# Attention plus routed FFN: mask on TensorE, routing by max-of-eight, a tile table in three pieces

## The edit

The mask is no longer loaded for every group and put into PSUM by VectorE: it is built once as 0 or -2^100 in bf16, and TensorE adds it to the scores with one more product per batch. The routing takes VectorE's max of eight and its index search, each once per batch, in place of a chain of reductions and comparisons over the chunk. The statistics of the first layer norm are done two groups per stage in stages 0 to 2, and their powers on GpSimd in pairs. The tile table is made in three pieces in place of two (after 12, 20 and 32 batches), the third for 33 tiles on. The tiles are ordered so that groups 5 and 6 are complete at tile 64 (`T3`), and only group 7 waits for the last tile. The row transpose of `b_in` and several loads at the start change places.

```diff
-CA, CB = 2, 3
-GA, GF = CHUNKS[CA][1], CHUNKS[CB][1]
+CA, CB, CC = 2, 3, 4
+GA, GF, GC = CHUNKS[CA][1], CHUNKS[CB][1], CHUNKS[CC][1]
...
-T0 = GF * GB * K + E
+T0, T3 = GF * GB * K + E, GC * GB * K + E
...
-EARLY = 64
+EARLY = 66
...
             def load_window(g):
-                for to, of in ((mk, mask_d), (gs, gauss_d)):
-                    sp.dma_start(to[:, g % 2]..., of[GB * g:GB * (g + 1), :]...)
+                sp.dma_start(gs[:, g % 2]..., gauss_d[GB * g:GB * (g + 1), :]...)
...
             for t in range(T2, T):
                 if t == EARLY:
-                    for a in range(UY):
-                        wait(sp, s_yst[a], stored(T0, a))
-                if t >= EARLY and t % 2 == 0:
-                    load_y((t - EARLY) // 2)
+                    wait_stores(T0)
+                if t >= EARLY:
+                    load_y(t - EARLY)
                 load_tile(t)
...
-            sp.wait_ge(s_f, NG - GF)
-            store_out(0, NG - GF)
-            for a in range(UY):
-                sp.wait_ge(s_yst[a], stored(T, a))
-            for g in range(GF, NG):
+            sp.wait_ge(s_f, 3)
+            store_out(0, 3)
+            wait_stores(T3)
+            for g in range(GF, GC):
                 load_y(g)
             sp.wait_ge(s_f, GF)
-            store_out(NG - GF, GF)
-            for g in range(GF, NG):
-                sp.wait_ge(s_f, g + 1)
-                sp.wait_ge(s_sum, g - GF + 1)
-                store_out(g, g + 1)
+            store_out(3, GF)
+            wait_stores(T)
+            load_y(GC)
+            sp.wait_ge(s_f, GC)
+            store_out(GF, GC)
+            sp.wait_ge(s_f, NG)
+            sp.wait_ge(s_sum, 1)
+            store_out(GC, NG)
...
# GpSimd, order of its work
-            rstd1(5)
-            scatter(0, 0, 3)
+            scatter(0, 0, 4)
             rstd2(2)
-            scatter(0, 3, 5)
-            rstd1(6)
-            scatter(0, 5, 8)
+            scatter(0, 4, 8)
             scatter(1, 0, 1)
             rstd2(3)
-            scatter(1, 1, 3)
-            rstd1(7)
-            scatter(1, 3, 8)
+            scatter(1, 1, 6)
             rstd2(4)
-            scatter(2, 0, 6)
+            scatter(1, 6, 8)
+            scatter(2, 0, 3)
             rstd2(5)
-            scatter(2, 6, 8)
-            scatter(3, 0, 4)
+            scatter(2, 3, 8)
             rstd2(6)
...
# VectorE, one attention stage
-                v.copy_predicated(sv, mk[:, a], neg...).then_inc(q["msk"], 1)
-                dve.wait_ge(q["msk"], st + 1)
                 v.tensor_reduce(nmax[:, a, :], sv, AX, ALU.max, negate=True)
+                if st < 3:
+                    stats1(2 * st + 2)
+                if st in RANKS:
+                    place(RANKS[st])
                 if g2 >= 0:
                     norm2(g2)
-                if gn < NG:
-                    stats1(gn)
+                if st < 3:
+                    stats1(2 * st + 3)
...
+            def pick(c, b0=0, b1=2 * GB):
+                for b in range(b0, min(b1, (hi - lo) * GB)):
+                    ins = v.max(top[:, b, :], logits[:, GB * lo + b, :])
+                link(ins)
+            def find(c, b0=0, b1=2 * GB):
+                for b in range(b0, min(b1, (hi - lo) * GB)):
+                    ins = v.max_index(which[:, b, :], top[:, b, :], logits[:, GB * lo + b, :])
+                link(ins)
+            def mark(c):
+                link(v.tensor_tensor(oh[:, h, :, :], which[:, h, 0:K]..., each..., ALU.is_equal))
+                v.tensor_tensor(cnt[c][:, h, :], oh[:, h, 0, :], oh[:, h, 1, :], ALU.add)
+                v.tensor_tensor(md[:, n], top[:, h, 1], top[:, h, 0], ALU.subtract)
+                link(v.tensor_copy(rows[:, n, SECOND], which[:, h, 1]))
...
# VectorE, in the tile loop after tile u: add_bias(u-3), copy_wi(u+2), find_rows(u), and
-  u=2 route(4, 0, 6); 3 norm2(7), route(4, 6, 12); 4 plan_b(); 5 place(4), route(5, 0, 6)
-  6 route(5, 6, 12); 7 place(5); 8 plan_end(); 9 to 11 table ops; 13 spread(T1, T, 2)
+  u=2 pick(4); 3 norm2(7); 4 find(4); 5 mark(4); 6, 7 table ops of piece 2; 8 place(4)
+  9 pick(5), find(5); 10 plan_c(); 11 mark(5); 12 spread(T1, T2, 2); 15 place(5)
+  16 plan_end(); 17, 18 table ops of piece 3; 22 spread(T2, T, 3)
# VectorE, after the loop
-            while done < GF * GB * K:
+            while done < GC * GB * K:
                 combine(done)
                 done += 1
-            for g in range(GF, NG):   # add_y of three groups
+            # add_y of group GC alone
...
# TensorE
             def scores(g):
...
                 for b in range(GB):
-                    ins = mm(o, xnT[:, g % 2, b, :], Gs[:, b, :], start=True, stop=True)
+                    mm(o, ident_b[:, GB * g + b:GB * g + b + 1].to_broadcast([NB, P]), mask[:, :], start=True, stop=False)
+                    ins = mm(o, xnT[:, g % 2, b, :], Gs[:, b, :], start=False, stop=True)
...
# TensorE, in the tile loop
-  u=4 gate_tokens(7), gate(7), rank(4); 6 rank(5); 12 spread(T1, T, 2)
+  u=5 gate_tokens(7); 7 rank(4); 8 gate(7); 11 spread(T1, T2, 2); 14 rank(5); 21 spread(T2, T, 3)
```

More of the change, by code:

```diff
@@ L83, in build @@
         tri, ones_b = sb("tri", [P, P], BF16), sb("ones_b", [P, P], BF16)
-        neg = sb("neg", [P, 512])
-        mhalf = sb("mhalf", [P, GB])
-        revidx = sb("revidx", [P, E])
+        ident_b = sb("ident_b", [NB, NB], BF16)
+        mhalf = sb("mhalf", [P, 2 * GB])
+        each = sb("each", [P, E])
         ecap, etile = sb("ecap", [P, E]), sb("etile", [P, E])
@@ L121, in build @@
         idle_a = sb("idle_a", [1, 1])
-        r1, r2, r3 = (sb(n, [P, 2 * GB, E]) for n in ("r1", "r2", "r3"))
+        top, which = sb("top", [P, 2 * GB, E]), sb("which", [P, 2 * GB, E], U32)
         oh = sb("oh", [P, 2 * GB, K, E])
         cnt = [sb(f"cnt{c}", [P, (hi - lo) * GB + 1, E], BF16) for c, (lo, hi) in enumerate(CHUNKS)]
-        m1, m2, k1, k2 = (sb(n, [P, 2 * GB]) for n in ("m1", "m2", "k1", "k2"))
         md, th = sb("md", [P, NB]), sb("th", [P, NB])
@@ L131, in build @@
         slot = sb("slot", [P, NB, K], U32)
-        seen, scaled, full_b, ceil_b, ceil_f = (sb(n, [P, E]) for n in ("seen", "scaled", "full_b", "ceil_b", "ceil_f"))
+        seen, scaled, full_b, ceil_b, ceil_c, ceil_f = (
+            sb(n, [P, E]) for n in ("seen", "scaled", "full_b", "ceil_b", "ceil_c", "ceil_f"))
         fillf, filli = sb("fillf", [P, E]), sb("filli", [P, E], I32)
-        num, first = sb("num", [P, 4, E]), sb("first", [P, 4, E])
-        ends, off, step_ = sb("ends", [P, 4 * E]), sb("off", [P, 4 * E]), sb("step_", [P, 4 * E])
-        hop, hops = sb("hop", [P, 4 * E]), sb("hops", [P, 1])
+        num, first = sb("num", [P, KINDS, E]), sb("first", [P, KINDS, E])
+        ends, off, step_ = (sb(n, [P, KINDS * E]) for n in ("ends", "off", "step_"))
+        hop, hops = sb("hop", [P, KINDS * E]), sb("hops", [P, 1])
         tid, over, eid = sb("tid", [P, 1]), sb("over", [P, E - 1]), sb("eid", [P, 1])
@@ L241, in _ @@
             load_ctx(1)
+            sp.wait_ge(s_g, 1)
+            sp.dma_start(gauss_d, gauss[:, :]).then_inc(s_wst, 16)
+            load_x(2)
+            load_x(3)
             sp.dma_start(wg[:, :], w_gate).then_inc(s_wg, 16)
             sp.dma_start(bin_r[:, :], b_in.rearrange("e (c m) -> (e c) m", m=P)).then_inc(s_bin, 16)
[L244 to L247, removed]
+            sp.wait_ge(s_wst, 16)
             load_window(0)
-            load_x(2)
             load_window(1)
-            load_x(3)
             load_ctx(2)
             load_x(4)
+            load_x(5)
             load_ctx(3)
+            load_x(6)
+            load_x(7)
             load_window(2)
@@ L297, in _ @@
                 load_tile(t)
+            fill_tails()
+            sp.wait_ge(s_tab, table_of(T2))
             sp.wait_ge(s_dummy, 16)
@@ L430, in _ @@
                 store_y(t)
-            for gr in range(GF, NG):
-                add_parts(gr)
+            add_parts(GC)
         @block.scalar
@@ L509, in _ @@
             step(0)
+            step(1)
             act.wait_ge(s_bT, 1)
             sc.activation(binT[:, :], p_binT[:, 0:E * MC], ACT.Copy).then_inc(s_bTc, 1)
-            for st in range(1, NG):
+            for st in range(2, NG):
                 step(st)
@@ L553, in _ @@
             act.wait_ge(s_wt, 2)
-            for g in range(GF, NG):
[L555 to L561, removed]
+            act.wait_ge(s_yb[GC], 16)
+            for b in range(DB, GB):
+                n = GB * GC + b
+                ins = sc.activation(part[:, b, :], yb[:, GC % GF, K * b + 1, :], ACT.Copy, scale=wt[:, 1, n:n + 1])
+            ins.then_inc(s_ft, 1)
         @block.vector
@@ L641, in step @@
                 ins.then_inc(q["al"], 1)
-                if gn < NG:
-                    shift1(gn)
-                more(4)
+                if st == 5:
+                    plan_a()
+                    for i in range(4):
+                        table_op(1, i)
                 if g1 >= 0:
```

(165 more changed lines are left out.)

194 lines of the change are left out of this document (80 added, 114 removed).

## The program it belongs to

```python
# x, ctx: 32 batches of 128 x 128; E = 8 experts, K = 2 chosen per row, hidden width 512
q = layernorm(x)
score = einsum('nqh,hk,nlk->nql', q, W_a, ctx)
score = where((idx < max(p_t - 16, 0)) | (idx > min(p_t + 16, len)), -1e9, score)
align = softmax(score) * exp(-(idx - p_t) ** 2 / 128)
x = x + tanh(concat([align @ ctx, q]) @ W_c.T)
t = layernorm(x)
top_w, top_idx = top_k(t @ W_gate, 2)
w = softmax(top_w)
x = x + sum over the two chosen experts of w * (gelu(t @ W_in[e] + b_in[e]) @ W_out[e] + b_out[e])
```

## The kernel as it stood

| what | us |
|---|---|
| median of 3 runs (lowest, highest) | 274.98 (274.66, 275.68) |
| profiled execution's own time; its span | 272.81; 271.1 |
| busy: TensorE, VectorE, ScalarE, GpSimd | 215.9, 167.4, 155.0, 158.4 |
| first row load of the tile loop arrives, TensorE goes on | 92.27 |
| first up product of the tile loop | 93.42 |
| last bias addition of the tile loop ends | 245.88 |
| 14 to 92 us (attention): VectorE busy, TensorE busy | 66.34, 61.70 of 78 |

### Profiler output for the unedited kernel

How to read it: one execution, slowest core, us unless ns; L and a number is a source line. 1 busy time by engine, 2 the same in 40 slices (tenths; PEclk the granted TensorE clock), 3 DMA queues, 4 the chain that set the end, 5 groups by cost and what they waited for, 6 DMA issues and landing times.

```text
span 271.1 us, 7185 instructions
## 1 busy us (share of the span) xinstructions
PE 215.9 (80%) x1735; PEld 202.3 (75%) x1735; DVE 167.4 (62%) x681; ACT 155.0 (57%) x530; POOL 158.4 (58%) x185
## 2 busy tenths in 40 slices
PE   6688887886994588749999999999999999992000
PEld 4367875775883477749999999999999999991000
DVE  3366998989878648755744545444454546768260
ACT  2489855764564365316667676766767676670210
POOL 6111324677876737777777777777777555554020
PEclk9999997997799599989999999999999999998555
DMA  6364774945710342212344423233223872004670
GB/s 177 104 199 92 207 247 128 277 119 183 186 40 31 97 107 70 62 61 82 102 109 130 116 81 89 85 98 87 85 81 89 242 225 98 31 31 118 212 213 0
DMA packets 38024, 32.47 MB, mean 120 GB/s; under 512 B 4753, under 2 KB 32723, under 8 KB 37984
## 3 DMA queue, kind: packets, MB, share of 16 engines
q1 hardware_dynamic: 33664, 23.48, 31.5%
q0 software_dynamic: 4320, 8.53, 9.1%
HBM read 20.74 MB, written 11.70 MB: 120 GB/s over the span
## 4 chain that ended last, share of the span: by engine, by line
PE 53%; DVE 17%; POOL 8%; DMA 5%; issue 5%; ACT 5%; SPq 2%; DVEq 1%; ACTq 0%; POOLq 0%
PE bank L1039 23%; PE bank L1051 23%; POOL slots L384 4%; POOL rs L368 4%; PE bank L1032 3%; DVE xs L813 2%; DVE st L585 2%; DVE al L639 2%; DVE rows L611 2%; DMA yb<-eout 1%; DMA eout<-ys,dst 1%; DVE mv L589 1%; DMA bin_r<-in_b_in 1%; ACT ex L462 1%; DVE xs L617 1%
## 5 line engine op out<-in xcount | busy, mean ns | idle before, releaser
L529 ACT ACTIVATE hid<-bank,binT 128x128 f32<-128x128 f32 x284 | 81.5, 369 | 51.4 <-PE bank L1039 50.7
L391 POOL DMA_INDIRECT eout<-ys,dst x71 | 70.8, 997 | 32.1 <-DVE ys L801 16.1
L1039 PE MATMUL bank<-xT,wi_t 128*128 128x128 f32 x568 | 76.8, 279 | 0.0
L1051 PE MATMUL bank<-wo,hid 128*128 x568 | 75.9, 278 | 0.8 <-DVE ys L801 0.8
L384 POOL DMA_INDIRECT slots<-rows,slot x64 | 63.1, 986 | 18.5 <-issue 17.0
L1039 PEld LDWEIGHTS bank<-xT,wi_t 128*128 128x128 f32 x568 | 70.8, 196 | 0.0
L1051 PEld LDWEIGHTS bank<-wo,hid 128*128 128x128 f32 x568 | 69.7, 193 | 1.2 <-issue 1.0
L801 DVE TENSOR_TENSOR ys<-bank,boutb 128x128 f32<-128x128 f32 x71 | 20.7, 292 | 41.5 <-PE bank L1051 39.9
L788 DVE COPY wi_t<-wi 128x512 f32 x71 | 31.8, 448 | 19.8 <-issue 17.2
L368 POOL TENSOR_TENSOR rs<-ve,mhalf 128x4 f32<-128x4 f32 x16 | 18.7, 1167 | 40.8 <-DVE ve L592 40.5
L1032 PE MATMUL bank<-ident,xin 128*128 128x128 f32 x71 | 20.0, 282 | 3.1 <-DMA xin<-slots 2.7
(11 more groups left out here) (137 smaller groups left out, 261.8 us busy)
## 6 DMA issues: line engine op xcount, KB each, us to landing
xin<-slots SPq DMA_DIRECT2D x71, 66.0 KB, 1.9
yb<-eout SPq DMA_DIRECT2D x8, 512.0 KB, 4.5
xs<-in_x SPq DMA_DIRECT2D x8, 256.0 KB, 4.5
enc<-in_ctx SPq DMA_DIRECT2D x8, 256.0 KB, 4.9
gs<-gauss_d SPq DMA_DIRECT2D x8, 256.0 KB, 4.8
wi<-in_w_in SPq DMA_DIRECT2D x4, 512.0 KB, 6.5
wo<-in_w_out SPq DMA_DIRECT2D x4, 512.0 KB, 7.5
eout<-ys,dst POOLq DMA_INDIRECT x71, 2.3
```

What stands on the lines that cost most here:

```text
L391: g.indirect_dma_start(eout, bass.IndirectOffsetOnAxis(ap=dst[a][:, :], axis=0), ys[a][:, :], None, bounds_check=NROWS - 1, oob_is_err=Fal ...
L529: ins = sc.activation(hid[t % 3][:, c, :], p_H[t % 2][:, c * P:(c + 1) * P], ACT.Gelu, bias=binT[:, bass.ds(ev * MC + c, 1)])
L1039: ins = mm(p_H[t % 2][:, c * P:(c + 1) * P], wi_t[t % 3][:, c * P:(c + 1) * P], xT[t % 2][:, :], start=True, stop=True)
L1051: ins = mm(p_Y(t), hid[t % 3][:, c, :], wo[:, bass.ds(ev * M + c * P, P)], start=c == 0, stop=c == MC - 1)
```

## Measured

New time over old: 0.9528, so faster.

| | before | after |
|---|---|---|
| median (lowest, highest), us | 274.98 (274.66, 275.68) | 261.89 (261.53, 263.01) |
| profiled execution; its span, us | 272.81; 271.1 | 261.81; 260.1 |
| first up product of the tile loop | 93.42 | 87.32 |
| from there to the end of the last bias addition | 152.46 | 149.10 |
| from there to the end of the span | 25.2 | 23.7 |

The ratio is 0.9528, 95% interval 0.9493 to 0.9562: faster by 13.1 us. The profiled execution of before lies 2.2 us under its median, so the two traces account for 11.0 us: 6.1 ahead of the tile loop, 3.4 in it, 1.5 behind it; where the other 2.1 us lie no trace shows.

What follows compares the result with a forecast made beforehand. The prediction took VectorE to bound the kernel up to the tile loop, TensorE in it, a serial tail behind it; attention 8, start 1, loop 5 and tail 4 sum to 18 us, so 257 us, 80% range 251 to 265.

Steps and rivals of the forecast that it cites:

- Attention: Attention stages ahead of the tile loop: 10.6 us of VectorE work go, of which 8 us count on the path.
- the start: Start of the kernel: the first transposes begin earlier, worth about 1 us.
- TensorE's four added products per stage: Attention stages: the products TensorE adds for the mask are small beside the rest; no size given.
- GpSimd's scatters: Ahead of the tile loop: they and the row loads behind them soon bind its start, so 8 of 10.6 us count.
- The mask copy: Attention: the masking copy of 0.70 us leaves VectorE in each of eight stages, 5.6 us in all.
- The routing: Ahead of the loop: four batches take some 1.5 us instead of 2.8; over four routings about 5 us go.
- only move: Attention: the statistics only move to earlier stages; no gain counted.
- The loop: Tile loop of 152 us, 135 if TensorE were undisturbed: fewer stalls and routing spread thinner bring 5 us back.
- The end: Tail: one group instead of three loaded and added after the last tile; most additions move into the store wait, saving about 4 us.
- the way to the other side: VectorE: max and index search cost 0.4 us each instead of 0.1, adding 19 us, giving 276 us; chance of slower 0.03.

## Afterwards

### Why the direction was right and the gain smaller than forecast

The change was forecast to bring 274.98 us to 257, a gain of 18, and brought it to 261.89, a gain of 13.1. The main cause of the gain is that VectorE, which worked in 10 of the 11 us of an attention stage, was relieved there: stages 3 to 6 took 44.7 us together and take 39.4, which is 5.3 of the 6.1 us gained ahead of the tile loop. With mask, routing and the first layer norm's statistics all put back on VectorE the kernel took 270.38 us, 8.5 of the 13.1 (3.2 of them are a wait that came in with the old statistics, as told below).

Of these, 5.1 are lost with the mask and the routing put back (266.96 us) and another 3.4 with the statistics put back to one group a stage as well. The new end gave 2.0 (268.91 with mask, routing and the old end, against 266.96). If these add, 2.6 us are left for what no run undid: the schedule of the tile loop with its three table pieces, the order of the stage, and the loads at the start. The shares depend on the order in which things are put back, as the next points show.

- *Attention, forecast at 8 us and 1 for the start, measured 6.1.* The start gave more than forecast, 2.2 us (first maximum at 13.86 us in place of 16.11), the stages behind it only 3.9. The step that failed is the price of the engine that received the mask. The forecast held TensorE's four added products per stage to be small beside the rest; but TensorE became the limit, with 9.15 us of work in a stage of 9.70. A mask product runs on 32 rows of the array between score products on 128, and one batch then takes 0.577 us from start to start. With the same products on all 128 rows it took 0.333, and the kernel 258.19 us; with one product of 512 columns for the four batches the kernel took 258.06. So the changes between 32 and 128 rows cost the kernel 3.7 us, 2.5 to 3.5 of them ahead of the tile loop in the two traces, where 2.9 were missing. The forecast also expected GpSimd's scatters to bind the start of the loop. They end the way to it in the trace after too, but no queue of them holds it: before its last scatters GpSimd waits for VectorE's statistics, up to 74.81 us. Before the change the chain ran through GpSimd from 65.69 to 82.18; what its new order of work gave by itself no run shows.
- *The mask copy, counted at 5.6 us of VectorE.* Its removal was real and its worth nothing as made: with the mask alone put back the kernel took 260.93 us, not distinguishable from 261.89. TensorE paid for what VectorE saved.
- *The routing, counted at 2.8 us before and 1.5 after.* Its size was nearly right for four batches (1.70), but the fourth routing ahead of the loop, of eight batches, saved only 0.6 us. With the old routing alone put back the kernel took 264.24 us, 2.4 more; of that 0.7 us lie ahead of the tile loop and 1.8 in it. Mask and routing back together cost 5.1 us, more than their sum of 1.4. Of this the loop took 1.8, and its start came 3.7 us later. These 3.7 were not lost in stages 3 to 6 (39.2 us against 39.4), but before them: 1.3 us until the first group's mask was loaded and copied, 1.5 in stage 1 with TensorE at a mean clock of 0.72, 1.6 in stage 2, where VectorE worked in 10.69 of 11.43 us.
- *The statistics, "only move".* This was counted at nothing, and cost 3.4 us when it was undone: stage 3 then began 3.2 us earlier, but stages 3 to 5 took 11.9 us each in place of 9.6. About half of these 7 us is a wait: in the new order of the stage VectorE stood 1.0 to 1.1 us in each of the three stages for GpSimd's power of the statistics just made. Without it some half a microsecond would be left (an estimate, 7 less 3.2 of waits, less the 3.2). So what the moved work is worth as such stays open, and "only move" may have been near the truth for it; what was overlooked is that early statistics have their powers ready in time.
- *The loop, forecast at 5 us, measured 3.4 in the traces.* The wait of 3.39 us for the last chunk's count is gone, and in the 33 us from the first up product 3.3 us without a matmul are left, where there were 6.8. The cheaper routing is 1.8 of the 3.4 (with the old one the loop took 150.9 us in place of 149.1).
- *The end, forecast at 4 us, measured 1.5 in the traces and 2.0 in the run.* The additions behind the last load did shrink from 5.49 to 1.40 us, but they did not move into the wait for free: loads of groups 5 and 6 left only at 237.70, after three groups were combined, and VectorE idled for 3.14 us; and the last scatter landed after 5.77 us in place of 3.75. With these loads issued earlier and the sums stored behind them the kernel took 258.19 us, 3.7 us less, where 2.0 to 2.5 were missing. This and the mask products on 128 rows were run apart, not together.

So every term but the start came out smaller than forecast, and only the start's 1.2 us too much made up for some of it. The direction was right for the reason given, the relief of VectorE; the sizes were too large because what limits next, TensorE in the stages and the late loads at the end, had no price.

That max or index search would be slow, the way to the other side that the forecast named, did not come: four maxima take 0.37 us, and an index search is a pair of 0.07 and 0.16 us, 0.14 us from one to the next.

### What to carry to other kernels

Work taken from the limiting engine pays only until the next engine limits, so give the engine that receives it a price from its own rows, and look at what stands around it: here small products of another row shape between full ones cost far more than their columns, and filling the missing rows with zeros, or joining the small products in one, took most of the cost away. When work moves between stages, look whether its result is now wanted sooner than another engine makes it. And at the end of a kernel issue the loads that somebody waits for as early as their data allow, with bulk stores behind them; here both were done in one run.

### What the runs showed of the hardware that was not expected

- Two changes between products on 32 and on 128 rows cost 0.24 us a batch (0.577 against 0.333 us from start to start), with the bf16 format kept. The Trainium skill, "TensorEngine Tiling (Array Packing)", section Tiling Modes, has the rule that a change of the mode drains the engine; the run without the changes, and the one with two a stage in place of eight (1.31 us for four batches against 2.21), are in line with it.
- An index search shows up as two instructions, a value load and a search, which overlap to 0.14 us a batch on 128 x 8 elements.
- TensorE's granted clock mattered in one place and not in another. With mask and routing back, TensorE stood idle for 2.58 and then 2.10 us in stage 0 and came back at the lower of its two levels, 1.2 in place of 2.4 GHz: a pair of products then took 0.43 us in place of 0.22, and stage 1, in which it was busy throughout, 9.35 us in place of 7.85. In the kernel before, the lower clock set no stage: stage 4 at a mean clock of 1.00 took 11.19 us and stage 3 at 0.85 took 11.07, both with VectorE busy for 10.1 to 10.2.
